# Two share transfers in flight, batch 1's chain ordered ahead, its rows scaled by ScalarE

## The chip, the cores and the metric

The kernel runs on the 8 NeuronCores of one Trainium2 chip. Each core has its own two batches and a copy of all weights; no core waits for another. The metric is the device time of the slowest core, in microseconds (us). TensorE is called PE here, VectorE DVE, ScalarE ACT, GpSimd POOL and SyncE, which issues the transfers, SP.

## The reference

Post-norm layer: attention, then a mixture of experts, each with a residual and a layer norm. It is cut here to what is computed; softmax, einsum and the rest are float32.

```python
# x: (16, 512, 128); 16 heads of 8; experts: 8, hidden 256, top 2
q, k, v = x @ Wq.T + bq, x @ Wk.T + bk, x @ Wv.T + bv
scores = where(chunk_mask, -inf, einsum(q, k) * attn_scale)
x = layernorm(x + softmax(scores) @ v @ Wo.T + bo)
probs = softmax(x @ Wg)                        # per token, 8 experts
top, idx = top_k(probs, 2); top = top / sum(top)
share = sum(one_hot(idx) * top)                # (tokens, 8), two nonzero
h = relu((x * (share > 0)) @ W1[e] + b1[e])
x = layernorm(x + sum_e share[:, e] * (h @ W2[e] + b2[e]))
```

## The kernel before

A core has two batches (b = 0, 1) of 512 tokens. Attention runs head by head; then each batch goes through a chain: transpose and normalise the attention result, project it, add the residual, take the statistics of the layer norm (deviation on POOL), scale the rows, transpose them (rows_T) and split them into a high and a low part (copy_rows on ACT, split_rows on DVE), form the gate's logits, their softmax and top two, and from these the shares (find_top and place_shares on DVE), which are transposed (weights_T) and copied (copy_weights on ACT). spread(b) on SP then writes the shares to DRAM (16 KB) and reads each expert's row back into all 128 partitions: eight transfers of 256 KB, one for each expert e, into the tile sbc.

The experts are computed without gathering: each expert has two units of 128 hidden values, so a batch has 16 units and U runs from 0 to 31. A unit is

- hidden(U), PE: three matmuls of 128x512 (high and low parts),
- relu(U), ACT, from PSUM to hs,
- weigh(U), DVE: hs times the share of the unit's expert (it waits for transfer e of the spread, two units for each transfer),
- high_hidden(U), ACT: the rounded copy,
- low_hidden(U): the difference, on POOL or on DVE (low_on_vector: in batch 0 every third unit, in batch 1 every second),
- experts_out(U), PE: three matmuls of 128x512 that add to the batch's output.

hs has 8 buffers, the rounded copies 6, and hidden 3 PSUM banks. Batch 0's chain and its first five hidden units lie inside attention. Batch 1's chain runs beside the units of batch 0. At the end of a batch come copy_y, tokens_out, the statistics of the second layer norm, its scaling and the store.

Each engine runs its instructions in the order of a list that is written out by hand: plan() puts each stage into a slot, and every engine walks through the slots and runs those stages of a slot that are its own, in the order in which plan() put them in. SLOT_ATTEND (called s below) is the slot after the last score. There is no reordering: a stage that waits holds all behind it on its engine. Semaphores carry the waits between engines.

first_scaled(b, half) scales the rows of the first layer norm: for batch 0 the first half is on POOL; all else, batch 1 among it, is on DVE. The spread's loop of before is

```python
for e in range(E):
    if b:
        sp.wait_ge(hs_done, HU * (b - 1) + HU // E * (e + 1))
    sp.dma_start(sbc[:, e, :],
                 shares[b, e:e + 1, :].broadcast_to([P, T])).then_inc(spread_in[e], 16)
```

Of the kernel before, what the change touches and what calls it, by code (L numbers as in the profile page):

```python
# [78 lines left out]
BEFORE_END = (89, 92, 94, 95, 95)  # L79
LAG = 13  # L80
ROWS_BEFORE = 2
# [13 lines left out]
def plan():  # L95
# [3 lines left out]
    def put(slot, *stage):  # L99
        at.setdefault(slot, []).append(stage)  # L100
# [49 lines left out]

    def expert(U, slot, spread, out):

        split = max(slot + 5, spread + 1 + U % HU)
        put(slot, "hidden", U)
        put(slot, "relu", U)
        put(max(slot + 2, spread), "weigh", U)
        put(split, "high_hidden", U)
        put(split + (2 if low_on_vector(U) else 0), "low_hidden", U)
        if U % HU == 0:
            put(out, "residual", U // HU)  # L160
            put(out, "biases_out", U // HU)
        put(out, "experts_out", U)


    s = SLOT_ATTEND
    first_hidden = [*BEFORE_END, *range(s + 1, s + 1 + 2 * (HU - len(BEFORE_END)), 2)]
    for u in range(HU):
        expert(u, first_hidden[u], s, s + 4 + 2 * u)
    put_values(s, B * NG - 1, (0, 1))
    for piece in range(2, len(VALUE_PIECES)):  # L170
        put(s + 1, "values", 1, NG - 1, piece)
    mix(1, ((s + 1, ("copy_pv", 1)),
            (s + 3, ("token_major", 0)), (s + 3, ("token_major", 1)), (s + 4, ("normalise", 0)), (s + 4, ("normalise", 1)),
            (s + 6, ("channels_T",)), (s + 5, ("copy_oT",)), (s + 7, ("project_out",)), (s + 7, ("first_norm",)),
            (s + 7, ("first_stats", 0)), (s + 9, ("first_stats", 1)), (s + 9, ("first_deviation",)),
            (s + 12, ("first_scaled", 0)), (s + 12, ("first_scaled", 1)), (s + 15, ("rows_T",)),
            (s + 16, ("copy_rows",)), (s + 15, ("split_rows",)), (s + 17, ("logits",)), (s + 17, ("copy_logits",)),
            (s + 19, ("logits_T",)), (s + 19, ("less_max",)), (s + 19, ("exp_logits",)), (s + 19, ("find_top",)),
            (s + 20, ("place_shares",)), (s + 24, ("weights_T",)), (s + 23, ("copy_weights",)), (s + 25, ("spread",))))

# [5 lines left out]

    e = first_hidden[-1] + 2
    y = e + LAG - 2
    finish(0, (y, y, y + 4, y + 4, y + 5, y + 6, y + 5, y + 8, y + 13, y + 9, y + 7))
    for u in range(HU):  # L190
        expert(HU + u, e + 2 * u, s + 25, e + LAG + 2 * u)
    f = e + 2 * HU + LAG - 2
    finish(1, (f, f, f, f + 3, f + 1, f + 3, f + 5, f + 7, f + 2, f + 5, f + 8))
# [3 lines left out]
def moe_attention_kernel(nc, xT_in, x_in, wqk_in, wvo_in, packed_in, w1_in, w2_in, out):  # L197
    PLAN, SLOT_END = plan()
    with ExitStack() as ctx:
# [48 lines left out]
        rstd = sb("rstd", [P, 2, NT])  # L248
        shift = sb("shift", [P, NT // 2])
        y1h = sb("y1h", [P, B, T], F32R)  # L250
        y1l = sb("y1l", [P, B, T], F32R)
# [108 lines left out]
        y1_done = sem("y1_done")  # L360
        y1_pool_done = sem("y1_pool_done")
        y1T_done = sem("y1T_done")
        y1h_done = sem("y1h_done")
# [105 lines left out]
        def _(sp):  # L469
# [61 lines left out]
            def spread(b):  # L531

                sp.wait_ge(scT_copied, b + 1)
                sp.dma_start(shares[b], scT[:, b, :]).then_inc(shares_out[b], 16)
                sp.wait_ge(shares_out[b], 16)
                if b == 0:

                    sp.wait_ge(w_low_done, W_PIECES)
                for e in range(E):
                    if b:  # L540

                        sp.wait_ge(hs_done, HU * (b - 1) + HU // E * (e + 1))
                    sp.dma_start(sbc[:, e, :],
                                 shares[b, e:e + 1, :].broadcast_to([P, T])).then_inc(spread_in[e], 16)
# [148 lines left out]
        def _(pe):  # L693
# [144 lines left out]
            def rows_T(b):  # L838
                pe.wait_ge(y1_pool_done, 1)
                pe.wait_ge(y1_done, 2 * b + 1)  # L840
                take("M", (y1l_done, b + 1))
# [104 lines left out]
        def _(act):  # L946
# [133 lines left out]
            def copy_y(b, half):  # L1080
# [4 lines left out]
                A(ysb[:, at], y_bank(b)[1][:, at], ACT.Identity).then_inc(y_copied, 1)  # L1085

            def second_scaled(b, half):
                if half == 1:
# [4 lines left out]
                    for i in range(NT // 2, NT):  # L1093
# [3 lines left out]

            stages = {"split_own": split_own, "put_rows": put_rows, "place_v": place_v, "split_high": split_high,
                      "copy_pv": copy_pv, "copy_oT": copy_oT, "copy_rows": copy_rows, "copy_logits": copy_logits,
# [20 lines left out]
        def _(dve):  # L1120
# [165 lines left out]
            def second_scaled(b, half):  # L1286
# [7 lines left out]
                if b:  # L1294
# [3 lines left out]

            stages = {"gate_weights": gate_weights, "bias_through": bias_through, "neg_max": neg_max,
                      "normalise": normalise, "first_norm": first_norm, "first_stats": first_stats,  # L1300
# [70 lines left out]
```

## Time and profile before

| | us |
|---|---|
| median of 3 runs | 193.65 (193.38 to 194.61) |
| the profiled execution, its own time | 194.62 |
| its span on the slowest core (core 4) | 192.9 |
| spans of the eight cores | 184.9 to 192.9 |
| busy on core 4: PE / DVE / ACT / POOL | 164.0 / 134.5 / 120.6 / 88.4 |

A busy share is an average over attention and experts, which have different limits; the time around the end is read from the stages behind the last score, from about 114 us on. A span is counted from the core's own first instruction. Where two cores are compared, 4 is the slowest and 5 its neighbour.

### The profile page before, as it was taken

What the parts mean: (1) busy time and instruction counts of PE and PEld (TensorE: products, weight loads), DVE (VectorE), ACT (ScalarE), POOL (GpSimd) and SP (SyncE); (2) the same over time, 40 slices, a digit from 0 to 9 for tenths busy, and PEclk for the clock granted to TensorE, in tenths of its full rate; (3) what the DMA queues carried; (4) which work ended last, traced back from release to release, by engine and by line L of the source; (5) the groups of instructions that cost most, each with busy time, mean ns of one, the idle gap of its engine ahead of it and who ended that gap; (6) DMA issues with size and microseconds to landing.
All of it is one profiled execution on the core that took longest, in us unless ns stands there. A gap on an engine that the chain in (4) does not pass through costs nothing.

```text
span 192.9 us, 3305 instructions; the slowest of 8 cores (184.9 to 192.9 us)
## 1 busy us (share of the span) xinstructions
PE 164.0 (85%) x1023; PEld 111.6 (58%) x1023; DVE 134.5 (70%) x441; ACT 120.6 (63%) x235; POOL 88.4 (46%) x127
## 2 busy tenths in 40 slices
PE   6689888989899998997988988879499939999860
PEld 5477765564655557566444564558366814788630
DVE  7289888687877867859771503989859149789952
ACT  8697696476776768446366692657555529279611
POOL 7676084136556836313343330816513516259612
PEclk9999999999999999999799999999879995599996
DMA  2826837998130300000000018400000293001001
GB/s 51 190 63 176 250 97 231 228 319 232 57 87 0 82 3 0 0 0 3 0 2 2 3 29 229 181 3 0 0 0 0 10 291 142 0 0 54 2 0 54
DMA packets 8689, 14.81 MB, mean 77 GB/s; under 512 B 1680, under 2 KB 2960, under 8 KB 8416
## 3 DMA queue, kind: packets, MB, share of 16 engines
q1 hardware_dynamic: 8672, 14.61, 27.3%
q8 instruction: 8, 0.13, 0.3%
q14 instruction: 9, 0.07, 0.1%
HBM read 10.51 MB, written 3.70 MB: 74 GB/s over the span
## 4 chain that ended last, share of the span: by engine, by line
PE 51%; DVE 14%; issue 10%; DMA 10%; ACT 8%; POOL 4%; SPq 1%; POOLq 1%; ACTq 0%; DVEq 0%
PE ps L793 9%; PE ps L778 9%; PE ps L748 7%; PE ps L878 6%; DMA sbc<-shares 6%; PE ps L896 5%; DVE hs L1280 4%; DVE ps L1165 3%; DMA wqk<-wqk_in 2%; ACT q_full L1017 2%; PE ps L760 2%; PE ps L723 2%; POOL probs L615 2%; DMA shares<-scT 2%; PE ps L762 1%
## 5 line engine op out<-in xcount | busy, mean ns | idle before, releaser
L1165 DVE CUSTOM_DVE_ANT_0 ps<-ps,neg 128x512 f32<-128x512 f32 (+3 forms) x128 | 60.2, 514 | 18.6 <-PE ps L748 18.2
L1027 ACT ACTIVATE probs<-ps 128x512 f32<-128x512 f32 (+1 forms) x96 | 47.8, 530 | 22.9 <-PE ps L778 22.3
L615 POOL TENSOR_SCALAR_AFFINE_SELECT probs<-probs 128x128 f32<-128x128 f32 x64 | 24.6, 406 | 48.9 <-ACT probs L1027 48.9
L676 POOL TENSOR_TENSOR k_head<-hs,k_head 128x512 fp32r<-128x512 f32 x19 | 29.8, 1578 | 30.4 <-ACT k_head L1078 30.4
L778 PE MATMUL ps<-q_full,k_head 128*128 128x512 f32 (+3 forms) x128 | 40.2, 362 | 3.2 <-ACT q_full L1017 3.2
L1280 DVE TENSOR_TENSOR hs<-hs,sbc 128x512 f32<-128x512 f32 x32 | 29.1, 942 | 17.2 <-DMA sbc<-shares 15.5
L748 PE MATMUL ps<-k_head,q_base 128*128 128x512 f32 (+3 forms) x128 | 37.5, 336 | 1.3 <-ACT k_head L1108 1.3
L778 PEld LDWEIGHTS ps<-q_full,k_head 128*128 128x128 f32 x128 | 22.9, 190 | 19.1 <-ACT probs L1027 10.3
L1068 ACT ACTIVATE hs<-ps,packed 128x512 f32<-128x512 f32 x32 | 21.9, 687 | 12.2 <-PE ps L878 12.1
L896 PE MATMUL ps<-k_head,w2h 128*128 128x512 f32 x64 | 26.9, 430 | 2.0 <-DVE k_head L1273 1.0
L793 PE MATMUL ps<-probs,v_aug 128*32 128x256 f32 (+2 forms) x384 | 26.9, 360 | 0.9 <-POOL probs L615 0.7
L1078 ACT ACTIVATE k_head<-hs 128x512 fp32r<-128x512 f32 x32 | 19.8, 626 | 12.4 <-DVE hs L1280 12.3
L748 PEld LDWEIGHTS ps<-k_head,q_base 128*128 128x128 f32 x128 | 22.5, 194 | 2.7 <-DVE q_base L1154 1.7
L1165 DVE DVE_READ_ACCUMULATOR2_ANT smax<- 128x1 f32 x128 | 17.9, 140 | 0.0
L896 PEld LDWEIGHTS ps<-k_head,w2h 128*128 128x128 f32 x64 | 12.8, 201 | 8.3 <-issue 3.6
L878 PE MATMUL ps<-y1h,w1h 128*128 128x512 f32 x32 | 14.3, 447 | 3.2 <-ACT hs L1068 3.2
L793 PEld LDWEIGHTS ps<-probs,v_aug 128*32 128x32 f32 x384 | 8.0, 109 | 11.5 <-issue 6.0
L878 PE MATMUL ps<-y1l,w1h 128*128 128x512 f32 x32 | 13.5, 421 | 0.0
L878 PE MATMUL ps<-y1h,w1l 128*128 128x512 f32 x32 | 13.4, 418 | 0.0
L896 PE MATMUL ps<-k_head,w2l 128*128 128x512 f32 x32 | 13.4, 417 | 0.0
L1273 DVE TENSOR_TENSOR k_head<-hs,k_head 128x512 fp32r<-128x512 f32 x13 | 10.9, 835 | 0.1
L878 PEld LDWEIGHTS ps<-y1h,w1h 128*128 128x128 f32 x32 | 6.5, 204 | 5.9 <-ACT hs L1068 4.1
(129 smaller groups left out, 207.9 us busy)
## 6 DMA issues: line engine op xcount, KB each, us to landing
sbc<-shares SPq DMA_DIRECT2D x16, 256.0 KB, 6.4
stacks<-y1h SPq DMA_DIRECT2D x8, 256.0 KB, 3.4
sbc<-w_in SPq DMA_DIRECT2D x2, 1024.0 KB, 10.1
k_head<-stacks SPq DMA_DIRECT2D x24, 48.0 KB
q_base<-stacks SPq DMA_DIRECT2D x24, 48.0 KB
stacks<-y1l SPq DMA_DIRECT2D x4, 256.0 KB, 3.9
wqk<-wqk_in SPq DMA_DIRECT2D x4, 128.0 KB, 4.5
xT<-xT_in SPq DMA_DIRECT2D x2, 256.0 KB, 4.2
```

The costliest lines, as they stand in the source:

```text
L615: G.affine_select(out=v, in_=v, compare_op=ALU.is_ge, fill=0.0, base=0, pattern=pattern, channel_multiplier=-1).then_inc(causal, 1)
L676: G.tensor_tensor(hs_l[:, U % HB, :], hs[:, U % SB, :], hs_h[:, U % HB, :].bitcast(F32), ALU.subtract).then_inc(hs_l_done, 1)
L748: mm = nc.tensor.matmul(max_bank(n)[1][:, at:at + P * (i + 1)], q_base[:, (NG * b + g) % 3, P * i:P * i + P], k_head[:, h, 0:P * (i + 1)], ...
L778: mm = nc.tensor.matmul(score_bank(n)[:, at:at + T - P * i], k_head[:, GH * g + j, P * i:P * i + P], q_full[:, (NG * b + g) % 2, P * i:T], ...
L793: mm = nc.tensor.matmul(PV[32 * j:32 * j + 32, q:end], v_aug[:, i, head_of(g, j), :], probs[:, n % 2, j, at:at + end - q], start=(piece == ...
L878: mm = nc.tensor.matmul(hidden_bank(U)[1], w[:, at:at + P], y[:, b, :], start=(k == 0), stop=(k == 2))
L896: mm = nc.tensor.matmul(y_bank(b)[1], w[:, C * u:C * u + C], h[:, U % HB, :], start=False, stop=(k == 2 and u == HU - 1))
L1027: A(probs[:, gg % 2, j, at:at + width], score_bank(n)[:, 0:width], ACT.Exp).then_inc(exp_done, 1)
L1068: A(hs[:, U % SB, :], hidden_bank(U)[1], ACT.Relu, bias=b1).then_inc(relu_done, 1)
L1078: A(hs_h[:, U % HB, :], hs[:, U % SB, :], ACT.Identity).then_inc(hs_h_done, 1)
L1165: ins = V.tensor_tensor_reduce(scores, scores, neg[:, T - P * (i + 1):T], 1.0, MASKED, ALU.add, ALU.max, smax[:, GH * g + j, i:i + 1])
L1280: V.tensor_tensor(hs[:, U % SB, :], hs[:, U % SB, :], sbc[:, u // 2, :], ALU.mult).then_inc(hs_done, 1)
```

## The change

Three things. First, in spread, transfer e waits until transfer e - 2 of the same batch has landed, so that two are in flight at a time. Second, batch 1's rows are scaled by ACT (y1 = rstd * z1 + shift1), with the shift -mean * rstd computed in one small DVE instruction (first_shift); the four tensor_scalar instructions on DVE are gone, and rows_T of batch 1 waits for ACT. Third, the slots from s on are written anew: hidden(5) comes behind the last values; the residual and biases of the output have slots of their own; the stages of batch 1's chain have other slots; weigh, high_hidden and low_hidden of each unit have slots of their own, those of batch 0 being earlier and those of batch 1 from s + 37 on; and the end of both batches has new slots.

```diff
+    def expert(U, hidden, weigh, high, out):
+        put(hidden, "hidden", U)
+        put(hidden, "relu", U)
+        put(weigh, "weigh", U)
+        put(high, "high_hidden", U)
+        put(high + low_on_vector(U), "low_hidden", U)
         put(out, "experts_out", U)
...
-            (s + 6, ("channels_T",)), (s + 5, ("copy_oT",)), (s + 7, ("project_out",)), (s + 7, ("first_norm",)),
-            (s + 7, ("first_stats", 0)), (s + 9, ("first_stats", 1)), (s + 9, ("first_deviation",)),
-            (s + 12, ("first_scaled", 0)), (s + 12, ("first_scaled", 1)), (s + 15, ("rows_T",)),
-            (s + 16, ("copy_rows",)), (s + 15, ("split_rows",)), (s + 17, ("logits",)), (s + 17, ("copy_logits",)),
-            (s + 19, ("logits_T",)), (s + 19, ("less_max",)), (s + 19, ("exp_logits",)), (s + 19, ("find_top",)),
-            (s + 20, ("place_shares",)), (s + 24, ("weights_T",)), (s + 23, ("copy_weights",)), (s + 25, ("spread",))))
+            (s + 7, ("channels_T",)), (s + 7, ("copy_oT",)), (s + 9, ("project_out",)), (s + 9, ("first_norm",)),
+            (s + 10, ("first_stats", 0)), (s + 11, ("first_stats", 1)), (s + 12, ("first_deviation",)),
+            (s + 14, ("first_shift",)), (s + 15, ("first_scaled", 0)), (s + 15, ("first_scaled", 1)), (s + 18, ("rows_T",)),
+            (s + 18, ("copy_rows",)), (s + 18, ("split_rows",)), (s + 21, ("logits",)), (s + 21, ("copy_logits",)),
+            (s + 23, ("logits_T",)), (s + 23, ("less_max",)), (s + 23, ("exp_logits",)), (s + 23, ("find_top",)),
+            (s + 25, ("place_shares",)), (s + 28, ("weights_T",)), (s + 28, ("copy_weights",)), (s + 28, ("spread",))))
+    first_hidden = [*BEFORE_END, *range(s + 5, s + 5 + 2 * (HU - len(BEFORE_END)), 2)]
+    for u in range(HU):
+        weigh = max(s - 2 + u, first_hidden[u] + 2)
+        expert(u, first_hidden[u], weigh, max(s, weigh + 1) if u > 2 else s, s + 4 + 2 * u)
+    for u in range(HU):
+        weigh = max(s + 37 + u, s + 29 + 2 * u)
+        expert(HU + u, s + 27 + 2 * u, weigh, weigh + 1, s + 41 + 2 * u)
+    put(s + 39, "residual", 1)
+    put(s + 40, "biases_out", 1)
...
                 for e in range(E):
+                    if e >= 2:
+                        sp.wait_ge(spread_in[e - 2], 16 * (b + 1))
...
             def rows_T(b):
-                pe.wait_ge(y1_pool_done, 1)
-                pe.wait_ge(y1_done, 2 * b + 1)
+                if b:
+                    pe.wait_ge(y1_act_done, B)
+                else:
+                    pe.wait_ge(y1_pool_done, 1)
+                    pe.wait_ge(y1_done, 1)
...
+            def first_scaled(b, half):
+                if b:
+                    act.wait_ge(shift1_done, 1)
+                    act.wait_ge(oT_done, b + 1)
+                    for i in range(2 * half, 2 * half + 2):
+                        ins = A(y1[:, i, :], z1[b][:, i, :], ACT.Identity, bias=shift1[:, i:i + 1], scale=rstd[:, 0, i:i + 1])
+                    ins.then_inc(y1_act_done, 1)
...
             def first_scaled(b, half):
-                if scaled_on_pool(b, half):
+                if b or scaled_on_pool(b, half):
                     return
...
+            def first_shift(b):
+                dve.wait_ge(rstd1_done, b + 1)
+                V.scalar_tensor_tensor(shift1[:, :], mv[:, 0, :, 0], -1.0, rstd[:, 0, :],
+                                       ALU.mult, ALU.mult).then_inc(shift1_done, 1)
```

## Rows read from the trace of the kernel before

**Rows 1.** Spans and granted clock by core, late and early core of a pair.

```profile
core 4: 192.9 us, clock 0.947
core 5: 185.1 us, clock 0.984
```

**Rows 2.** The page, granted TensorE clock of core 4 in 40 slices.

```profile
PEclk9999999999999999999799999999879995599996
```

**Rows 3.** SP's queue, core 4: start, us, issue.

```profile
113.52 4.07 SPq L543 DMA_DIRECT2D sbc<-shares  x8
151.03 4.35 SPq L543 DMA_DIRECT2D sbc<-shares  x8
```

**Rows 4.** SP's queue, core 5.

```profile
112.72 3.66 SPq L543 DMA_DIRECT2D sbc<-shares  x8
147.84 3.69 SPq L543 DMA_DIRECT2D sbc<-shares  x8
```

**Rows 5.** DVE's timeline, core 4: start, us, instruction [idle before <-releaser].

```profile
118.68 5.86 DVE L1280 TENSOR_TENSOR hs<-hs,sbc 128x512 f32<-128x512 f32 x6 [8.39 <-DMA sbc<-shares]
...
157.13 3.58 DVE L1280 TENSOR_TENSOR hs<-hs,sbc 128x512 f32<-128x512 f32 x4 [7.08 <-DMA sbc<-shares]
```

**Rows 6.** DVE's timeline, core 5.

```profile
116.40 5.88 DVE L1280 TENSOR_TENSOR hs<-hs,sbc 128x512 f32<-128x512 f32 x6 [6.98 <-DMA sbc<-shares]
...
123.89 0.34 DVE L1194 RECIPROCAL rsum<-ps 128x32 f32<-128x32 f32 x1
...
126.54 0.69 DVE L1280 TENSOR_TENSOR hs<-hs,sbc 128x512 f32<-128x512 f32 x1
...
132.84 3.03 DVE L1216 TENSOR_SCALAR o_tok<-x_tok,mv,rstd 128x128 f32<-128x128 f32 x4 [0.30 <-POOL rstd L651]
...
142.83 0.91 DVE L1249 TENSOR_TENSOR wsum<-top 128x4 f32<-128x4 f32 x1
...
144.79 0.19 DVE L1264 TENSOR_TENSOR sc<-pick 128x32 f32<-128x32 f32 x1
...
151.03 1.29 DVE L1280 TENSOR_TENSOR hs<-hs,sbc 128x512 f32<-128x512 f32 x2 [4.24 <-DMA sbc<-shares]
...
174.32 2.37 DVE L1273 TENSOR_TENSOR k_head<-hs,k_head 128x512 fp32r<-128x512 f32 x2
```

**Rows 7.** Windows, core 4: busy us (instructions) by engine, clock, DMA, GB/s.

```profile
153.00:155.00 2.00, 2.00 (x10) 1.61 (x9) 0.00 (x0) 0.00 (x0) 0.23 (x1) 1.00 0.83 44
...
157.00:159.00 2.00, 0.00 (x0) 0.00 (x0) 1.87 (x3) 1.14 (x3) 0.43 (x1) 0.99 1.05 406
...
161.00:169.00 8.00, 8.00 (x19) 4.88 (x18) 6.85 (x14) 3.74 (x8) 3.04 (x2) 0.50 0.01 4
```

**Rows 8.** Windows, core 5.

```profile
153.00:155.00 2.00, 1.99 (x7) 1.15 (x7) 2.00 (x3) 1.74 (x4) 0.74 (x1) 1.00 0.93 259
```

**Rows 9.** PE's timeline, core 4.

```profile
138.25 0.89 PE L843 MATMUL ps<-ident,o_tok 128*128 128x128 f32 x4 [2.42 <-issue]
...
159.12 0.79 PE L878 MATMUL ps<-y1h,w1h 128*128 128x512 f32 x1 [3.25 <-ACT hs L1068]
```

**Rows 10.** PE's timeline, core 5.

```profile
135.98 0.63 PE L843 MATMUL ps<-ident,o_tok 128*128 128x128 f32 x4 [2.42 <-issue]
```

**Rows 11.** POOL's timeline, core 5.

```profile
174.53 1.60 POOL L676 TENSOR_TENSOR k_head<-hs,k_head 128x512 fp32r<-128x512 f32 x1 [1.29 <-ACT k_head L1078]
```

**Rows 12.** Transfers of line 543, core 5: from issue to landing.

```profile
DMA to landing us min/median/max: 3.1/5.4/8.3
```

**Rows 13.** ACT's timeline, core 5.

```profile
145.68 0.59 ACT L1060 ACTIVATE scT<-ps 8x512 f32<-8x512 f32 x1 [1.93 <-PE ps L865]
...
167.35 0.79 ACT L1094 ACTIVATE o_tok<-ps,shift,rstd 128x128 f32<-128x128 f32 x2
```

**Rows 14.** The chain of waits, core 5: start, us, what.

```profile
139.97 0.70 PE ps L878 x3
```

**Rows 15.** Transfers of line 543, core 4.

```profile
DMA to landing us min/median/max: 5.1/6.4/7.3
```

More of the change, by code:

```diff
@@ L79 @@
 BEFORE_END = (89, 92, 94, 95, 95)
-LAG = 13
 ROWS_BEFORE = 2
@@ L149, in plan @@
             (89, ("place_shares",)), (91, ("weights_T",)), (91, ("copy_weights",)), (89, ("spread",))))
[L151 to L161, printed above, removed]
+    def expert(U, hidden, weigh, high, out):
[4 more added lines that the diff above has]
+        put(high + low_on_vector(U), "low_hidden", U)
         put(out, "experts_out", U)
     s = SLOT_ATTEND
-    first_hidden = [*BEFORE_END, *range(s + 1, s + 1 + 2 * (HU - len(BEFORE_END)), 2)]
-    for u in range(HU):
-        expert(u, first_hidden[u], s, s + 4 + 2 * u)
     put_values(s, B * NG - 1, (0, 1))
@@ L171, in plan @@
         put(s + 1, "values", 1, NG - 1, piece)
+    put(s + 2, "residual", 0)
+    put(s + 4, "biases_out", 0)
     mix(1, ((s + 1, ("copy_pv", 1)),
             (s + 3, ("token_major", 0)), (s + 3, ("token_major", 1)), (s + 4, ("normalise", 0)), (s + 4, ("normalise", 1)),
[L174 to L179 removed]
+            (s + 7, ("channels_T",)), (s + 7, ("copy_oT",)), (s + 9, ("project_out",)), (s + 9, ("first_norm",)),
[13 more added lines that the diff above has]
+    put(s + 40, "biases_out", 1)
     def finish(b, slots):
@@ L185, in finish @@
             put(slot, name, b, *(x for x in args if x is not None))
[L187 to L192, printed above, removed]
+    y = s + 35
+    finish(0, (y, y, y + 2, y + 2, y + 4, y + 5, y + 5, y + 8, y + 8, y + 9, y + 9))
+    f = s + 72
     finish(1, (f, f, f, f + 3, f + 1, f + 3, f + 5, f + 7, f + 2, f + 5, f + 8))
@@ L249, in moe_attention_kernel @@
         shift = sb("shift", [P, NT // 2])
+        shift1 = sb("shift1", [P, NT])
         y1h = sb("y1h", [P, B, T], F32R)
@@ L361, in moe_attention_kernel @@
         y1_pool_done = sem("y1_pool_done")
+        y1_act_done = sem("y1_act_done")
+        shift1_done = sem("shift1_done")
         y1T_done = sem("y1T_done")
@@ L1096, in second_scaled @@
                     ins.then_inc(out_act_done, 1)
-            stages = {"split_own": split_own, "put_rows": put_rows, "place_v": place_v, "split_high": split_high,
+            stages = {"first_scaled": first_scaled, "split_own": split_own, "put_rows": put_rows, "place_v": place_v, "split_high": split_high,
                       "copy_pv": copy_pv, "copy_oT": copy_oT, "copy_rows": copy_rows, "copy_logits": copy_logits,
@@ L1297, in second_scaled @@
                 scaled(1, last_tiles(0), out_sb, out_done, range(NT // 2))
-            stages = {"gate_weights": gate_weights, "bias_through": bias_through, "neg_max": neg_max,
+            stages = {"first_shift": first_shift, "gate_weights": gate_weights, "bias_through": bias_through, "neg_max": neg_max,
                       "normalise": normalise, "first_norm": first_norm, "first_stats": first_stats,
```

## The prediction, made before the changed kernel was run

> **What bounds the kernel now.** I read the cores first [rows 1]. Core 4 sets the time with 192.9 us, and its clock is lower than that of its neighbour core 5, which needs 185.1 us for the same program. So there are two questions: what both cores wait for, and what only the late one waits for. The slices of core 4 [rows 2] show the granted TensorE clock near half of its full level in two neighbouring slices, about 159 to 169 us.
>
> Then I read the SP queue, because everything before the end hangs on the eight transfers that spread a batch's shares. On core 4 they are issued from 113.52 us for batch 0 and from 151.03 us for batch 1 [rows 3]; on core 5 from 112.72 and 147.84 us [rows 4]. DVE's first multiplication with the shares starts at 118.68 and 157.13 us on core 4 [rows 5] and at 116.40 and 151.03 us on core 5 [rows 6]. Each core's span is therefore a sum of five pieces:
>
> | | first issue | first landing L0 | X: weigh to second issue | landing L1 | tail | span |
> |---|---|---|---|---|---|---|
> | core 5 | 112.72 | 3.68 | 31.44 | 3.19 | 34.07 | 185.1 |
> | core 4 | 113.52 | 5.16 | 32.35 | 6.10 | 35.77 | 192.9 |
>
> Core 4 loses 0.8 us at the start, 4.4 us in landings, 0.9 us in X and 1.7 us in the tail. The landings are the larger part. The windows show how they come about: in 153 to 155 us core 4's transfers, issued 2 us before, move 44 GB/s [rows 7], while core 5, whose eight were issued first, moves 259 GB/s in the same stretch of its own clock [rows 8]; once core 5 is done, core 4 gets 406 GB/s [rows 7]. So eight transfers issued at once by one core stand ahead of its neighbour's first one. The losses of clock follow from it: PE has no work left while it waits, 3.25 us on core 4 before 159.12 us and 2.42 us before 138.25 us [rows 9]; after the longer gap the granted clock is 0.50, that is 1.2 GHz, all through 161 to 169 us [rows 7]. Core 5 has the same 2.42 us gap at 135.98 us [rows 10] and keeps its clock, so such a gap is a risk and no certainty.
>
> In the tail DVE is the bound, not PE: on core 5 it runs from 151.03 us without a stall worth naming to the last subtraction at 174.32 + 2.37 = 176.7 us. Two DVE instructions took 2.37 us there and one alone took 0.69 us [rows 6]; the long ones are those that run beside a POOL subtraction (1.60 us at 174.53) [rows 11].
>
> **The change, part by part.**
>
> *Two transfers at a time.* Transfer e is now issued when e - 2 has landed. The first needs no such wait, so its latency without a rival is that of the least landing on core 5, 3.1 us [rows 12]; I take 3.3 us for a core whose neighbour is quiet. For the late core of a pair, at most two of the neighbour's transfers can stand ahead. At core 4's undisturbed 406 GB/s [rows 7] 256 KB take 0.65 us; two of them less what has passed cost about 0.7 us. So L0 and L1 on core 4 become 4.0 us (bounds 3.1 and the present 5.2 and 6.1). This saves 1.2 + 2.1 = 3.3 us on core 4 and almost nothing on core 5. The price: the later shares land in pairs, some 3.3 to 4 us apart. Units 4 and 5 need transfer 2, at 3.3 to 4 us after the first weigh; DVE arrives there after some 4.8 us (three multiplications, a subtraction, one more, at the 0.98 us each that the first six took [rows 6]). In batch 1 four units need DVE for about 25.7/4 = 6.4 us and two transfers bring their shares, so the pace is covered again. SP has only batch 0's stores behind these waits, and in the old order they go out after 168 us. I cost the waits at zero, with the price once that cover is gone in the rivals.
>
> The Trainium skill speaks against issuing less at once: DMA: Bandwidth & Descriptors, section Anatomy of one DMA, puts about 2.0 us of fixed cost on each transfer of the GpSimd path, so transfers in line hide it and paced ones pay it. By an estimate from that page a pair would need 2.0 + 1.2 = 3.2 us, and four pairs 12.8 us; the sum stays the same, since 3.2 us is below both covers named above. The trace's least landing of 3.1 us agrees with it.
>
> *Rows of batch 1 scaled by ACT.* Removed from DVE: four instructions, 3.03 us on core 5 beside POOL [rows 6]. Added to ACT: four of the kind that took 0.79 us for two [rows 13], 1.5 us. Added to DVE: one small instruction for the shift, 0.16 us, or about 1.2 us if it meets POOL; I take 0.16, because POOL's next subtraction needs ACT's copy, which comes after the shift. But ACT's queue has the copy of unit 8 ahead, and DVE's has unit 8's multiplication ahead of the shift: 1.2 us. Step: 2.8 us instead of 3.07, so -0.3.
>
> The Trainium skill (SBUF — State Buffer, section Who interferes with whom) says that a VectorE instruction with two SBUF inputs contends with a GpSimd instruction that reads SBUF. Our rows agree: 0.69 alone, 2.37 for a contended pair. Work on ACT escapes this, but in the tail the same pairs meet as before.
>
> *The order.* I laid both written orders side by side and followed batch 1 through them with the durations of core 5, from its first multiplication. PE's unit (three 128x512 matmuls) is 0.70 us [rows 14].
> - To the normalisation: old 7.49 us (116.40 to 123.89) [rows 6]. One multiplication fewer stands ahead, and less of POOL: 6.0. But the copy of the attention result on ACT now waits for units 0 to 2, so it comes no earlier. -1.5.
> - To the first norm: one more PE unit ahead of the transposes and of the projection. +1.0.
> - Statistics and deviation: POOL has unit 6's subtraction (up to 1.6 us [rows 11]) ahead of the deviation, and one multiplication on DVE is gone from between. +0.1.
> - Scaled rows: -0.3 (above).
> - Copy of the rows: ACT has two ReLUs and a copy ahead, 1.7 us instead of 1.2. +0.5.
> - Logits to the softmax: ACT waits for unit 11 before it copies the logits. +0.2.
> - Top two and shares: unit 13's multiplication is now between them, +0.6; the 0.91 us of the small sum [rows 6] is a meeting with POOL that may now be missed, -0.35. Together +0.3 (bounds -0.1 and +0.6).
> - Copy of the weights: the old order lets ACT do it right after the transposes, 0.89 us behind the shares (144.79 to 145.68) [rows 6, 13]. The new one has unit 14's copy and unit 16's ReLU ahead of it on ACT, and that copy waits for unit 13's subtraction and unit 14's multiplication on DVE: 0.6 + 0.6 + 0.55 + 0.6. +1.8.
>
> Sum: X becomes 31.4 + 2.1 = 33.5 us. Bounds: 31.4, if DVE meets POOL less often than on the old path, and 35, if each of two meetings costs 0.8 more. So the order does not shorten the chain, in my sum; the last step takes back what the first ones gain. What it does change is that PE has one unit less left when the shares land.
>
> *Tail.* DVE's 16 multiplications, 8 subtractions and batch 0's statistics all still come after L1, so 34.1 us stay (core 5). PE after the landing has 16 + 9 units, 17.5 us, inside DVE's 25.7. PE's gap ahead of the first unit of batch 1: from the transposes of the weights, some 4.9 us before the issue, it has ten units and 2.1 us of small work left, so it is done at issue + 4.2. The unit can start 2.9 us after the landing (multiplication 0.6, copy 0.6, POOL 1.6). The gap is about 2.0 us on core 5 and 2.7 us on core 4, instead of 3.25. I take full clock on core 4 (34.1).
>
> **Sum for core 4:** 113.5 + 4.0 + 33.5 + 4.0 + 34.1 = 189.1 us; core 5 comes to 112.7 + 3.3 + 33.5 + 3.3 + 34.1 = 186.9, slower than now. The profiled run took 194.62 us, 1.7 more than its span, so 190.8. That run is 0.97 us above the median of 193.65; the same ratio from the median gives 189.9. I say 190.3.
>
> **Rivals.**
> 1. *The clock falls in the tail all the same.* For it: a gap of 2.42 us cost core 4 its clock at 138 us. Against: core 5 kept it. Tail 35.8: 192.5.
> 2. *The chain does get shorter,* X at 31.4 or less, because the first steps free DVE before POOL interferes. For it: the first step's 7.49 us are mostly contention. Against: the waits in ACT's queue can be read off the order. 113.5 + 4 + 31.4 + 4 + 34.1 + 1.7 = 188.7.
> 3. *Pacing does not shorten the late core's landing,* for instance because the delay is not the neighbour's depth of queue. Then 113.5 + 5.2 + 33.5 + 6.1 + 35.8 + 1.7 = 195.8.
> 4. *The pace becomes the bound (slower).* Place: unit 4's multiplication of batch 0, ahead of batch 1's normalisation on DVE. It decides from a pair time of 4.8 us. Landings of up to 7.3 us are there with eight in line [rows 15]; at 7 us the chain gets 2.2 us longer on top of rival 3: 198.0.
>
> **How the numbers follow.** Forecast 0.36 (190.3, its own spread 188.8 to 191.5); rival 1 0.24, as the gap lies nearer to the 2.42 us that can cost the clock than to none; rival 2 0.18; rival 3 0.12; rival 4 0.10. About 1% (1.9 us) is what a measurement can tell from no change, so faster means below 191.7 and slower above 195.6. Faster: the forecast, rival 2 and the near side of rival 1, 0.36 + 0.18 + 0.02 = 0.56. Same: the rest of rival 1 and most of rival 3, 0.32. Slower: rival 4 and a little of rival 3, 0.12. The range leaves out rival 4 and the far side of rival 2: 187.5 to 195.8.
>
> **What would show it.** Right: first landings of 3.1 to 4.3 us on all cores, spans of the cores closer together, fast cores no faster than 185; ACT's copy of batch 1's weights some 3 us behind the shares on DVE; PE's clock full after 160 us; DVE busy throughout the tail. Wrong: DVE waiting for transfers 2 to 7; the second issue more than 33.5 + 1 or less than 33.5 - 1 us behind the first multiplication; half clock on the slowest core after its gap.

## The result: slightly slower, and outside the range

The changed kernel took 196.2 us (median, 195.74 to 196.67), the kernel before 194.13 us beside it. The ratio is 1.012, with a 95% interval of 1.0066 to 1.0174. The prediction said 190.3 us, 187.5 to 195.8, and more likely faster than not; the time lies above the range. The profiled execution took 196.44 us. Every ratio here leaves out the executions in which the cores of one die ran longer and at a lower clock than the others.

The cores of the changed kernel, spans and granted TensorE clock; core 4 is again the last one:

```profile
core 0: 188.6 us, clock 0.985
...
core 4: 194.7 us, clock 0.955
core 5: 193.8 us, clock 0.957
...
core 7: 187.7 us, clock 0.992
```

Before, core 5 finished 7.8 us ahead of core 4 [rows 1]; now it is nearly as late. The two cores of each pair (0 and 1, 2 and 3, and so on) have become more alike, 0.9 to 3.1 us apart instead of 3.6 to 7.8, but this pair at the late end. The page's row of slices (granted clock, core 4) shows where:

```profile
PEclk9999999999999999999799999579999998899996
```

The half clock at 159 to 169 us [rows 2] has shrunk to a shorter stretch, the two slices of 8 at 161 to 170 us, and another has come, in the slices around 121 to 131 us, where before there was none.

The chain can be followed on core 4 in three queues. SP, start and time of the issue of each spread; then from issue to landing of these transfers:

```profile
114.79 12.53 SPq L548 DMA_DIRECT2D sbc<-shares  x8
...
155.22 14.04 SPq L548 DMA_DIRECT2D sbc<-shares  x8
```

```profile
DMA to landing us min/median/max: 3.1/4.0/5.2
```

Eight issues took some 4 us before [rows 3] and take 12.5 and 14.0 us with the waits, and the median landing fell from 6.4 us [rows 15] to 4.0. DVE, the same core (start, us, instruction, idle time before it and what ended it):

```profile
119.03 1.89 DVE L1301 TENSOR_TENSOR hs<-hs,sbc 128x512 f32<-128x512 f32 x3 [7.45 <-DMA sbc<-shares]
...
124.79 0.34 DVE L1210 RECIPROCAL rsum<-ps 128x32 f32<-128x32 f32 x1
...
138.54 0.16 DVE L1249 SCALAR_TENSOR_TENSOR shift<-mv,rstd 128x4 f32<-128x4 f32 x1
...
146.79 0.19 DVE L1259 TENSOR_REDUCE lmax<-ps 128x4 f32<-128x32 f32 x1 [1.29 <-PE ps L866]
...
150.27 0.19 DVE L1285 TENSOR_TENSOR sc<-pick 128x32 f32<-128x32 f32 x1
...
159.88 1.90 DVE L1301 TENSOR_TENSOR hs<-hs,sbc 128x512 f32<-128x512 f32 x3 [7.26 <-DMA sbc<-shares]
...
179.24 0.78 DVE L1294 TENSOR_TENSOR k_head<-hs,k_head 128x512 fp32r<-128x512 f32 x1 [1.19 <-ACT k_head L1086]
...
182.42 0.77 DVE L1294 TENSOR_TENSOR k_head<-hs,k_head 128x512 fp32r<-128x512 f32 x1 [1.19 <-ACT k_head L1086]
```

These rows answer to [rows 5] and give the same five pieces as in the prediction. The columns of X are: to the normalisation (rsum), on to the maximum of the logits (lmax), on to the shares (sc), on to the second issue.

| | first issue | L0 | X | parts of X | L1 | tail | span |
|---|---|---|---|---|---|---|---|
| predicted, core 4 | 113.5 | 4.0 | 33.5 | | 4.0 | 34.1 | 189.1 |
| after, core 4 | 114.79 | 4.24 | 36.19 | 5.76 + 22.00 + 3.48 + 4.95 | 4.66 | 34.82 | 194.7 |
| after, core 0 | 113.60 | 3.30 | 33.10 | 5.77 + 18.89 + 3.49 + 4.95 | 3.81 | 34.79 | 188.6 |
| before, core 0 | 112.93 | 4.13 | 31.34 | 7.48 + 17.24 + 3.65 + 2.97 | 3.47 | 33.73 | 185.6 |

Cores 0 and 4 run one program, and all their parts of X agree but one, from the normalisation to the logits: 18.89 us on core 0, 22.00 on core 4. There the clock differs. The windows of core 4 (busy us and instructions of PE, PEld, DVE, ACT, POOL; then the granted clock, DMA, GB/s), and below them the same stretch of core 0:

```profile
120.00:124.00 4.00, 1.88 (x9) 1.55 (x10) 3.90 (x4) 2.07 (x4) 3.26 (x2) 0.83 0.60 134
124.00:128.00 4.00, 4.00 (x8) 2.01 (x8) 2.84 (x7) 1.23 (x2) 1.28 (x1) 0.50 0.60 164
```

```profile
124.00:128.00 4.00, 4.00 (x25) 3.31 (x25) 2.16 (x5) 2.35 (x5) 1.26 (x2) 1.00 0.53 135
```

A clock of 0.50 is the lower level, 1.2 GHz: PE is busy throughout, but only 8 matmuls fall into the 4 us, against 25 on core 0, of which 12 are short transposes. What PE did before is on its timeline, core 4 and then core 0:

```profile
122.12 1.53 PE L821 MATMUL ps<-ident,pv_sb 128*128 128x128 f32 x8 [2.14 <-ACT pv_sb L1047]
```

```profile
120.00 1.09 PE L821 MATMUL ps<-ident,pv_sb 128*128 128x128 f32 x8 [1.23 <-ACT pv_sb L1047]
```

PE stood still for 2.14 us on core 4 and for 1.23 us on core 0, ahead of the transposes of batch 1's attention result. They wait for ACT's copy of that result (pv_sb), and ACT's timeline of core 4 says why the copy is late:

```profile
119.75 1.83 ACT L1086 ACTIVATE k_head<-hs 128x512 fp32r<-128x512 f32 x3 [2.55 <-DVE hs L1301]
121.49 0.58 ACT L1047 ACTIVATE pv_sb<-ps 128x512 f32<-128x512 f32 x1
...
139.20 1.63 ACT L1100 ACTIVATE o_tok<-x_tok,shift,rstd 128x128 f32<-128x128 f32 x4
...
153.16 0.57 ACT L1068 ACTIVATE scT<-ps 8x512 f32<-8x512 f32 x1
```

ACT sits idle until the first share has landed, then copies units 0, 1 and 2, and only then comes the copy that PE waits for. So the chain of batch 1 starts only when batch 0's shares are there, on all cores alike. On cores 2 to 5 the gap was 1.74 to 2.14 us and this part of X 22.0 to 22.9 us; on cores 0, 1, 6 and 7 it was 1.11 to 1.27 us and the part 18.9 to 20.4.

The gap can be computed. From core 4's rows, PE runs out of work at 122.12 - 2.14 = 119.98, 5.19 us after the first issue, and can go on 3.09 us after the first multiplication. So gap = L0 + 3.09 - 5.19 = L0 - 2.1. That gives 1.2 for core 0 (measured 1.23), 1.0 for core 1 (1.12) and 1.8 for core 2 (1.83).

### The profile page after: what moved, and what is told of

It is laid out like the page before. It is cut to its first block, busy times and chain, and to the rows that moved or that the text cites. A ratio compares the mean times of both kernels' runs of the same rounds, so it can differ in the third digit from the quotient of the medians.

```text
span 194.7 us, 3312 instructions; the slowest of 8 cores (187.5 to 194.7 us)
## 1 busy us (share of the span) xinstructions
PE 165.1 (85%) x1023; PEld 112.2 (58%) x1023; DVE 127.7 (66%) x438; ACT 123.1 (63%) x239; POOL 86.0 (44%) x127
## 4 chain that ended last, share of the span: by engine, by line
PE 47%; DVE 18%; issue 12%; ACT 10%; DMA 8%; POOL 1%; SPq 1%; POOLq 1%; ACTq 0%; DVEq 0%
PE ps L783 10%; PE ps L798 10%; PE ps L753 8%; DVE hs L1301 7%; DMA sbc<-shares 5%; DVE ps L1181 3%; PE ps L904 3%; PE ps L717 2%; ACT q_full L1025 2%; DMA xT<-xT_in 2%; PE ps L886 2%; PE ps L765 2%; ACT k_head L1086 2%; PE ps L767 2%; PE ps L728 2%
## 5 line engine op out<-in xcount | busy, mean ns | idle before, releaser
L681 POOL TENSOR_TENSOR k_head<-hs,k_head 128x512 fp32r<-128x512 f32 x19 | 27.1, 1430 | 37.4 <-ACT k_head L1086 37.2
L1301 DVE TENSOR_TENSOR hs<-hs,sbc 128x512 f32<-128x512 f32 x32 | 25.5, 827 | 19.2 <-DMA sbc<-shares 14.7
L783 PEld LDWEIGHTS ps<-q_full,k_head 128*128 128x128 f32 x128 | 22.9, 190 | 19.0 <-ACT probs L1035 10.3
L1294 DVE TENSOR_TENSOR k_head<-hs,k_head 128x512 fp32r<-128x512 f32 x13 | 11.8, 911 | 4.9 <-ACT k_head L1086 4.7
L886 PE MATMUL ps<-y1l,w1h 128*128 128x512 f32 x32 | 13.0, 408 | 0.0
```

The source lines that it names most:

```text
L681: G.tensor_tensor(hs_l[:, U % HB, :], hs[:, U % SB, :], hs_h[:, U % HB, :].bitcast(F32), ALU.subtract).then_inc(hs_l_done, 1)
L783: mm = nc.tensor.matmul(score_bank(n)[:, at:at + T - P * i], k_head[:, GH * g + j, P * i:P * i + P], q_full[:, (NG * b + g) % 2, P * i:T], ...
L886: mm = nc.tensor.matmul(hidden_bank(U)[1], w[:, at:at + P], y[:, b, :], start=(k == 0), stop=(k == 2))
L1301: V.tensor_tensor(hs[:, U % SB, :], hs[:, U % SB, :], sbc[:, u // 2, :], ALU.mult).then_inc(hs_done, 1)
```

## The experiments

**Pacing alone.** The kernel before, with only this:

```diff
 for e in range(E):
+    if e >= 2:
+        sp.wait_ge(spread_in[e - 2], 16 * (b + 1))
```

> The kernel before with one edit: each share transfer waits for the one two places ahead. Theory (the pacing shortens the first landing of late cores and costs nothing; what slowed the full change is the new order): first landings of 3.1 to 4.7 us on all cores as after the change instead of 3.2 to 6.3, and a time 1 to 2% below before, ratio 0.98 to 0.99. Rival (the paced transfers themselves slow it): DVE waits for a transfer after the first, ratio 1.00 or above.

Measured: ratio 0.9801 to the kernel before (0.974 to 0.9863). Spans of 182.1 to 186.8 us, L0 3.2 to 4.5 and L1 3.2 to 3.9 us on all cores, X 31.4 us (30.3 on two cores), tail 33.7 to 33.8. DVE and PE of core 4:

```profile
116.44 5.88 DVE L1282 TENSOR_TENSOR hs<-hs,sbc 128x512 f32<-128x512 f32 x6 [6.66 <-DMA sbc<-shares]
...
151.32 3.59 DVE L1282 TENSOR_TENSOR hs<-hs,sbc 128x512 f32<-128x512 f32 x4 [4.47 <-DMA sbc<-shares]
```

```profile
136.03 0.63 PE L845 MATMUL ps<-ident,o_tok 128*128 128x128 f32 x4 [2.42 <-issue]
```

DVE runs six multiplications of batch 0 and four of batch 1 without a wait between them, so the pace is covered. Only on core 0, with a first landing of 4.45 us, did it wait 0.42 us for the third transfer, ahead of unit 4. The two parts of the change have opposite signs: pacing gains 2.0%, and from 0.9801 to 1.012 the rest (the order and ACT's scaling) costs 3.3%, some 6 us. Set beside the slowest core here (core 2, first issue at 114.88, span 186.8), core 4 of the changed kernel loses 0.9 us in L0, 4.8 in X, 1.1 in L1 and 1.1 in the tail.

**The new order without pacing.** The changed kernel without the two lines of above.

> The changed kernel without the wait between share transfers, all eight at once. Theory (the order costs, the pacing helps): the landings of late cores go back to 5 to 6 us, PE's gap ahead of the attention transposes grows from 2 to 3 or 4 us, ratio to before 1.02 to 1.03. Rival (pacing costs): ratio at or below 1.00.

Measured: ratio 1.0286 (1.0195 to 1.0377). The second landings were 3.2 to 3.6 us, better than expected for eight in line, perhaps because the cores had drifted apart, which is not shown. The landings of batch 0 did the harm, the first up to 6.42 us on core 5. PE of core 0:

```profile
123.58 1.97 PE L819 MATMUL ps<-ident,pv_sb 128*128 128x128 f32 x8 [4.59 <-ACT pv_sb L1045]
```

The gap was 4.59 us there, 4.41 on core 5 and 3.22 on core 3, with X of 39.2, 37.4 and 36.3 us; on core 6 a gap of 2.36 us went with an X of 38.7. Cores 1, 4 and 7, with gaps up to 1.5 us, had 33.2, but core 2, with one of 1.31 us, had 34.6. For core 5, L0 - 2.1 gives 4.3. For core 0, with an L0 of 4.43 us, it gives only 2.3: there the second transfer was late as well, DVE waited 2.16 us for it ahead of unit 2, and the copy of unit 2 stands ahead of the copy that PE waits for. So the new order makes the kernel pay twice for a late landing, and pacing shields it from that.

**The attention result copied first.** The changed kernel, with its copy put one slot earlier:

```diff
-    mix(1, ((s + 1, ("copy_pv", 1)),
+    mix(1, ((s, ("copy_pv", 1)),
```

That puts the copy ahead of the copies of units 0 to 2 on ACT.

> The changed kernel with the copy of batch 1's last attention result ahead of the copies of units 0 to 2 on ACT, so that it no longer waits for the first shares. Theory (this wait opens a gap of 1.1 to 2.1 us on PE before the transposes, after which four of eight cores ran 6 us at half clock, which makes X 36.2 instead of 33.1 us): the gap goes to about 0.7 us, all cores keep the clock there, X about 33 us or less on all cores, 3 us less on the slowest core than the change, ratio to before 0.99 to 1.00. Rival (X is long because of the waits further down in ACT's queue): X stays above 35 us on some cores, ratio 1.01.

Measured: ratio 1.0033 (0.9991 to 1.0075), a little above what was expected. All cores kept their full clock from 112 to 150 us, and X was 33.2 to 34.1 us on all eight. PE of core 4:

```profile
116.94 1.09 PE L821 MATMUL ps<-ident,pv_sb 128*128 128x128 f32 x8
...
123.11 0.66 PE L829 MATMUL ps<-ident,o_tok 128*128 128x128 f32 x4 [1.75 <-DVE o_tok L1212]
```

The wait ahead of the transposes is gone, and a gap of 1.75 us has come one step later, where PE waits for the normalisation on DVE. There it cost no clock. Where the clock was full anyway, the early copy shortens nothing: X was 33.1 to 33.2 us with the late copy on cores 0 and 7, and is 33.2 to 34.1 us with the early one. So the copy's place in ACT's queue costs X up to 3 us, and all of it through the clock.

**The gap filled.** The changed kernel with nine matmuls of 128x512 that nobody reads, in token_major(1, 0), the stage of the transposes of batch 1's attention result:

```diff
+if b and half == 0:
+    pe.wait_ge(exp_done, SLOT_ATTEND)
+    for n in range(9):
+        nc.tensor.matmul(ST[0], ident_r[:, :], y1h[:, 0, :], start=True, stop=True)
```

> The changed kernel with nine matmuls of 128x512 that nobody reads put on PE into its gap ahead of the attention transposes of batch 1; no wait is shortened. Theory (the loss is the clock that follows the gap, not the gap): full clock from 116 to 132 us on all cores, X about 33 us on all, ratio to before 0.99 to 1.00. Rival (the gap's own length, or the order behind it, is the loss): X as in the change on the slow cores, ratio 1.01 or more.

Measured: ratio 0.9956 (0.9916 to 0.9996), 1.6% below the changed kernel's. PE of core 2, and its window:

```profile
119.75 2.26 PE L816 MATMUL ps<-y1h,ident_r 128*128 128x512 f32 x9
121.85 1.03 PE L825 MATMUL ps<-ident,pv_sb 128*128 128x128 f32 x8
```

```profile
124.00:128.00 4.00, 4.00 (x21) 3.30 (x22) 2.83 (x7) 2.73 (x6) 1.30 (x1) 1.00 0.64 166
```

Nothing comes earlier: the copy still waits for the landing. Only PE is kept busy, the clock stays full, and X is 33.1 to 34.2 us. This separates the two effects of the wait. The idle time itself costs little, the clock after it costs 3 us. On cores 2 to 4 the filling even held the transposes back by 0.5 to 0.8 us. Some cores still lost about 1 us after the later gap of 2.2 us ahead of rows_T.

**ACT's scaling in the old order.** The kernel before with pacing, ACT's scaling, and the shift at s + 12:

```diff
-            (s + 12, ("first_scaled", 0)), (s + 12, ("first_scaled", 1)), (s + 15, ("rows_T",)),
+            (s + 12, ("first_shift",)), (s + 12, ("first_scaled", 0)), (s + 12, ("first_scaled", 1)), (s + 15, ("rows_T",)),
```

> The kernel before with the paced transfers and with batch 1's rows scaled by ACT, in the old order (the small shift instruction stands where the rows were scaled on DVE). Theory (ACT scaling takes 1.6 us instead of 3.0 beside POOL, so PE's gap of 2.42 us ahead of the rows' transposes falls to 1.2 us or less, and the chain gets 1.2 us shorter): X 30.2 us instead of 31.4, ratio to before 0.970 to 0.977. Rival (ACT's queue delays the scaling or what follows it, or another wait ends last): X stays at 31.4 us, ratio 0.98 as with the pacing alone.

Measured: ratio 0.978 (0.9711 to 0.985), the same as pacing alone. DVE, ACT and PE of core 3:

```profile
132.72 1.23 DVE L1249 SCALAR_TENSOR_TENSOR shift<-mv,rstd 128x4 f32<-128x4 f32 x1 [0.30 <-POOL rstd L656]
```

```profile
133.98 1.65 ACT L1100 ACTIVATE o_tok<-x_tok,shift,rstd 128x128 f32<-128x128 f32 x4 [2.08 <-DVE shift L1249]
```

```profile
135.68 0.66 PE L851 MATMUL ps<-ident,o_tok 128*128 128x128 f32 x4 [2.24 <-ACT o_tok L1100]
139.07 0.63 PE L859 MATMUL ps<-y1h,wg_r 128*8 128x512 f32 x2 [1.34 <-DVE y1l L1254]
```

Here the shift met POOL's subtraction (1.27 us from 132.66) and took 1.23 us instead of 0.16, on all eight cores. PE's gap ahead of the rows shrank from 2.42 only to 2.24 us, and a second one of 1.34 us came ahead of the logits. From the normalisation to the logits it took 18.0 us, 0.8 more than with pacing alone. Scaling on ACT is worth nothing in the old order.

**The copy of the weights right behind the shares,** on top of the copy of the attention result first:

```diff
-            (s + 25, ("place_shares",)), (s + 28, ("weights_T",)), (s + 28, ("copy_weights",)), (s + 28, ("spread",))))
+            (s + 25, ("place_shares",)), (s + 28, ("weights_T",)), (s + 26, ("copy_weights",)), (s + 28, ("spread",))))
```

> The changed kernel with two stages of ACT's list moved: the copy of the attention result ahead of the copies of units 0 to 2, and the copy of batch 1's weights ahead of unit 14's copy and unit 16's ReLU. Theory (each wait in ACT's in-order list counts in full): from the shares on DVE to the issue 3.1 us instead of 4.95, so X 32.0 us instead of 33.8, about 1.8 us less than with the first move alone, ratio to before 0.993 to 0.997. Rival (something else ends last there, such as the transposes on PE behind unit 16): 4.5 us or more from the shares to the issue, ratio 1.00.

Measured: ratio 0.9893 (0.9844 to 0.9942). ACT of core 1, and DVE:

```profile
145.03 0.57 ACT L1068 ACTIVATE scT<-ps 8x512 f32<-8x512 f32 x1
```

```profile
144.12 0.19 DVE L1285 TENSOR_TENSOR sc<-pick 128x32 f32<-128x32 f32 x1
```

The copy is 0.91 us behind the shares; in the changed kernel it is 153.16 - 150.27 = 2.89 us. From the shares to the issue it takes 2.96 us instead of 4.95, and X is 31.2 to 32.0 us on seven cores. On core 3 it is 33.5: a gap of 1.89 us ahead of the transposes of the normalised result, where most cores have 1.75, was followed by half clock. The tail gave part of the gain back: 35.7 to 36.2 us, not the 34.8 or 35.8 of the changed kernel. DVE's subtractions on core 1 wait for ACT's copies five times there, 4.4 us in all.

**The subtraction on DVE one slot later.** The same with:

```diff
-        put(high + low_on_vector(U), "low_hidden", U)
+        put(high + low_on_vector(U) * (2 if U >= HU else 1), "low_hidden", U)
```

> As the kernel with two moved stages, and in batch 1 the subtractions on DVE stand two slots behind the copy they need instead of one, as in the old order. Theory (the tail grew from 33.8 to 34.8 us because DVE waits 0.7 to 1.2 us for ACT ahead of five subtractions): tail 33.8 us, ratio 0.988 to 0.992. Rival (the tail is bound by DVE's meetings with POOL, and less idling only makes more of them): tail stays at 34.8 us.

Measured: ratio 0.9768 (0.9721 to 0.9815). The waits of DVE on core 1 in 160 to 190 us (total us, times, longest), without this edit and with it:

```profile
DVE k_head L1294 <- ACT k_head L1086: 3.8, 4, 1.2
```

```profile
DVE k_head L1294 <- ACT k_head L1086: 0.7, 1, 0.7
```

The tail is 33.6 to 33.9 us on all cores, that of the kernel before where its clock held. So the distance of one slot between ACT's copy and DVE's subtraction of it was the loss in the tail. Two cores (1 and 5) had the gap of 1.87 us ahead of the transposes of the normalised result and lost 1.3 us to half clock behind it. With all three taken away, the new order comes to 0.9768, where pacing alone in the old order has 0.9801: it gains nothing that can be measured.

**The wait made in the old order.** Pacing alone, and the copies of units 1 and 2 ahead of the copy of the attention result:

```diff
-        put(split, "high_hidden", U)
+        put(SLOT_ATTEND + 1 if U in (1, 2) else split, "high_hidden", U)
```

> The kernel before with the paced transfers and one thing of the new order: the copies of units 1 and 2 stand ahead of the copy of the attention result on ACT. PE, DVE, POOL and SP run the same list as with the pacing alone. Theory (this order is what makes the chain wait for the first shares and opens PE's gap): the attention result is copied 1 to 1.5 us later, PE's gap ahead of its transposes grows by as much to 1.2 to 2.4 us, and cores where it is above 1.7 us lose 3 us to half clock: ratio 0.985 to 1.00 instead of 0.980. Rival (the gap needs the moved hidden unit too, or DVE is what the chain waits for there): X 31.4 us on all cores, ratio 0.980.

Measured: ratio 0.9762 (0.9698 to 0.9826), no slower than pacing alone. The profiled execution took 193.28 us, where those behind the ratio took 188.75 to 189.69, so its spans are not used. In it the gap appeared, 1.07 to 2.09 us on seven cores. PE of core 7:

```profile
121.06 1.72 PE L818 MATMUL ps<-ident,pv_sb 128*128 128x128 f32 x8 [1.84 <-ACT pv_sb L1041]
```

Core 7 had X 36.0 us after it, but cores 0 and 1, with gaps of 2.0 and 2.1 us, had 33.2, with 18.9 and 18.7 us from the normalisation to the logits instead of 17.2. Core 5, with a gap of 1.77 us, lost no clock behind it. So the gap can be made this way, but the time of the kernel doesn't show its price, and only core 7 paid it in full, in an execution that was long for other reasons too. That counts against a strict form of the theory: the gap makes the lower clock possible, not certain. Whether the executions behind the ratio had the gap is not known; in the profiled one DVE waited for the third transfer too, up to 1.44 us on six cores.

**Other depths of the pacing,** in the old order: four, and one in flight.

```diff
+                    if e >= 4:
+                        sp.wait_ge(spread_in[e - 4], 16 * (b + 1))
```

> The kernel before with one edit: each share transfer waits for the one four places ahead, so four are in flight. Theory (a late core's first transfer stands behind what its neighbour has in line, so the landing grows with that depth): first landings of the late cores 4 to 5 us, between the 3.1 to 4.5 of depth two and the 5.1 to 6.3 of depth eight; ratio to before 0.985 to 0.995. Rival (any pacing breaks the jam, the depth does not matter): landings and ratio as with two, 0.980.

```diff
+                    if e >= 1:
+                        sp.wait_ge(spread_in[e - 1], 16 * (b + 1))
```

> The kernel before with each share transfer waiting for the one just ahead, one in flight. Theory (first landings are as good as with two, but a transfer now lands only every 3.2 us, slower than DVE takes two units in the first stretch of batch 0): first landings 3.1 to 3.6 us, DVE waits for transfers 1 and 2, 1.5 to 3 us longer to the normalisation, ratio 0.985 to 1.00. Rival (one in line is enough, as DVE is never ahead): ratio 0.980 or below.

Measured: four 0.9831 (0.9772 to 0.9891), one 0.9896 (0.9832 to 0.996). Four can't be told from two in time; its first landings were 3.2 to 4.8 us, and those of one 3.1 to 4.5. With one, DVE waits inside the units, as on core 2:

```profile
119.21 1.29 DVE L1282 TENSOR_TENSOR hs<-hs,sbc 128x512 f32<-128x512 f32 x2 [1.91 <-DMA sbc<-shares]
122.64 1.68 DVE L1282 TENSOR_TENSOR hs<-hs,sbc 128x512 f32<-128x512 f32 x2 [2.13 <-DMA sbc<-shares]
```

The normalisation came 8.7 to 9.4 us after the first multiplication instead of 7.5, and the tail was 35.2 to 36.6 us. A pair of units' shares then takes 3.2 to 3.4 us from one multiplication to the next, more than DVE's work for it. This is the mechanism of the prediction's fourth rival, at a depth that the change doesn't have. The Trainium skill (DMA: Bandwidth & Descriptors, Anatomy of one DMA) puts about 2.0 us of fixed cost on each transfer of the GpSimd path; the median landing with one in flight was 3.2 us on this core, on SP's queue, of which 256 KB at 406 GB/s [rows 7] are 0.65 us; the trace agrees that most of it is not the moving.

**All gaps filled.** The kernel with the three repairs and 1, 6 and 8 unread matmuls ahead of the transposes of the attention result, of its normalised form, and of the rows. And the old order with pacing and the eight ahead of the rows:

```diff
+if b:
+    pe.wait_ge(z1_done, B)
+    for n in range(8):
+        nc.tensor.matmul(ST[0], ident_r[:, :], y1h[:, 0, :], start=True, stop=True)
```

> The changed kernel with the two stages of ACT moved and DVE's subtractions two slots behind, and 15 matmuls that nobody reads put into PE's gaps ahead of three of batch 1's transposes (attention, normalised result, rows). Theory (what is left of the loss is clock in the 1.75 and 2.2 us gaps, about 1.1 us on three of eight cores): full clock through the chain on all cores, X 31.2 to 32.0 us everywhere, ratio to before 0.970 to 0.975. Rival (the filling delays the transposes as much as the clock gives): ratio 0.977 as without it.

> The kernel before with paced transfers and eight matmuls that nobody reads in PE's 2.42 us gap ahead of the rows' transposes of batch 1. Theory (that gap costs about 1 us of clock on some cores): X 31.4 us on all cores, 0.3 to 0.5% below the pacing alone, ratio 0.975 to 0.980. Rival (no gain where the slowest core is set by its start and landing): ratio 0.980.

Measured: 0.971 (0.9659 to 0.9761) and 0.9756 (0.9712 to 0.98). The page's clock row of the first one's core 7, the slowest:

```profile
PEclk9999999999999999999889999999999999999996
```

The clock was full from 112 to 172 us on all eight cores, with X of 31.2 to 32.0 us. Both ratios are the lowest of their orders, but the intervals overlap with those without the filling, so the last half per cent is not shown. In the old order two cores lost clock all the same, after first landings of 4.9 and 5.0 us and gaps of 0.95 and 1.10 us ahead of the attention transposes, which this run doesn't fill; DVE also waited 1.25 and 1.12 us for the third transfer on these two. The best of all, 0.971, beats both kernels.

## Why the prediction was wrong

**The step that failed** is a price that the prediction put at nothing in the first step of its order, "to the normalisation": the clock that PE loses while the copy of the attention result is waited for. The prediction read the two queues rightly: that copy on ACT now waits for units 0 to 2, "so it comes no earlier". The step's own length was right too, 5.8 us for 6.0. But it took the 1.5 us on DVE and did not ask what PE does until that copy comes. The order had taken hidden units from in front of the transposes, so PE had nothing left. With the predicted L0 of 4.0 the gap is 4.0 - 2.1 = 1.9 us, and behind gaps of that size cores 2 to 5 ran at half clock. Its price is +3.1 us in X on core 4 (22.00 against 18.89), of the 5.6 us by which the span missed. That the clock and not the wait is the price is shown by the filled gap: X comes back to 33.1 to 34.2 us and the time down by 1.6%, to a median of 192.5 us, inside the predicted range. The copy first brings X back as well, and the time down by 0.9%; its interval just meets that of the changed kernel.

The trace of before held that price, on a core that the prediction did not read. PE of core 4 before, at the same transposes:

```profile
121.15 1.09 PE L816 MATMUL ps<-ident,pv_sb 128*128 128x128 f32 x8 [1.18 <-ACT pv_sb L1039]
```

It ran dry at 119.97, 6.45 us after its first issue, 1.26 us later than in the new order, and went on 2.47 us after the first multiplication [rows 3, 5], 0.6 us sooner. So in the old order the gap is L0 - 4.0: none on core 5, 1.2 us on core 4. But core 3 had an L0 of 6.02 us. PE of core 3 before, and its window:

```profile
121.75 1.82 PE L816 MATMUL ps<-ident,pv_sb 128*128 128x128 f32 x8 [2.12 <-ACT pv_sb L1039]
```

```profile
124.00:128.00 4.00, 4.00 (x7) 1.85 (x7) 3.93 (x6) 0.35 (x1) 2.27 (x2) 0.50 0.00 0
```

There a gap of 2.12 us is followed by half clock, and X was 34.81 us instead of 31.3. The prediction weighed the clock twice, in the tail and at 138 us, and not at this place.

**Landings:** right. L0 of 3.1 to 4.2 and L1 of 3.2 to 4.7 us; core 4 had 4.24 and 4.66 for 4.0 and 4.0. Together +0.9 us, inside the bounds. Rival 3 is refuted, and pacing by itself gives 2.0%. Rival 4 did not occur on any core of the changed kernel. At its place, unit 4, DVE did wait for the third transfer in the old order with two in flight, on cores whose first landing was late: 0.42 us on one core with pacing alone, and up to 1.25 us on three cores of the run with the gap ahead of the rows filled. The cover that the prediction saw there is thin. The 3.1 us that the prediction sets beside its estimate for a pair is the landing of a single transfer.

**X without the clock:** right as a sum, 33.1 us on core 0 for 33.5. Normalisation 5.77 for 6.0; from there to the logits +1.65 for +1.5 (the first norm, statistics, scaling, copy of the rows, logits together); shares -0.16 for +0.3; copy of the weights +1.98 for +1.8, and moving that copy by two slots took exactly this back. Rival 2, a shorter chain, did not occur. The shift took 0.16 us in the new order, as taken, and 1.23 beside POOL in the old one, near the 1.2 named. That agrees with the Trainium skill (SBUF — State Buffer, Who interferes with whom), by which a VectorE instruction with two SBUF inputs contends with a GpSimd one that reads SBUF.

**Tail:** 34.8 us for 34.1, +0.7. Rival 1 came in part: PE of core 4 had a gap of 1.66 us ahead of the first expert output behind the landing, not the 2.7 foreseen, and ran at half clock behind it, but for some 3.4 us (estimated from the mean of 0.57 below), where it had been 8 and more [rows 7]:

```profile
163.05 0.47 PE L904 MATMUL ps<-k_head,w2h 128*128 128x512 f32 x1 [1.66 <-ACT k_head L1086]
```

```profile
163.00:167.00 4.00, 3.95 (x11) 3.16 (x12) 3.93 (x9) 1.54 (x3) 2.47 (x2) 0.57 0.48 113
```

That cost nothing, as core 0 has the same tail at full clock; rival 1 would have given 35.8. What made the tail longer are the subtractions on DVE, which wait for ACT's copies four times, 0.7 to 1.2 us each, 3.8 us in all on core 4, for a tail 1.1 us longer than the 33.7 of core 0 before. On cores 6 and 7 the tail was 35.8 us, at full clock: DVE waited 0.53 and 0.24 us for batch 1's second transfer there, and the multiplication behind the wait met POOL. The prediction had put such waits at zero; neither core is the slowest. The prediction kept DVE's tail because its instructions were the same, and did not look at the distance in slots between each and the copy it reads. The run with that distance doubled gives 33.6 to 33.9.

**Start:** the first issue came at 114.79 us for 113.5, +1.3. It is at 111.3 to 114.9 us on the cores of the old order with pacing too, and up to 115.3 in others, so it goes with the execution and not with the change. It can't be foretold core by core.

The five together, 1.3 + 0.2 + 2.7 + 0.7 + 0.7 = 5.6 us, are the miss of the span. Without the clock's 3.1 us it would have been 2.5.

**What stays open:** why one gap costs the clock and another of the same size doesn't. The run that made the gap in the old order lost nothing in its ratio. And no run puts the hidden units back in front of the transposes in the new order, so their share in the gap is read from the queues (1.3 us of work) and not measured.

## What to carry to other kernels

When an order is rewritten, follow each engine's queue to the point where it runs dry, the one that isn't the bound too: the moved copy and the moved hidden units cost nothing on ACT or DVE, and 3 us on PE. Read every core of the trace of before, as the outlier here, core 3, showed what a gap at this place can cost. And separate the parts of a bundled change before judging it: two lines of pacing were worth 2%, and the rest of it took 3% back.

## What the runs showed of the hardware

- The more transfers of 256 KB each core has in flight, the later the first landing of the late core of a pair. With eight it was up to 6.0 us before and 6.4 us in the new order without pacing, and in every pair of before one core's was 1.3 to 1.8 us later than the other's. With four in flight it was at most 4.8 us, with two at most 4.0 to 5.1, by the run, and with one 4.5. Most of the gain comes with the first halving. That it is the neighbour's transfers, and not those of other cores, that stand ahead is inferred and not tested.
- Gaps of PE ahead of the transposes of the attention result: in the changed kernel those of 1.1 to 1.3 us mostly left the clock at its full level (one core of four lost 1.5 us), and those of 1.74 to 2.14 us were followed by 1.2 GHz on four cores of four. Without pacing those of 1.2 to 1.5 us did harm on one core of four (1.31 us, 1.5 us lost), and the four of 2.4 us and more all did. In the kernel before 1.5 and 1.6 us did none and 2.12 us cost 3.5 us. One step later, ahead of the transposes of the normalised result, 1.73 to 1.77 us cost nothing on any core, and 1.87 to 1.90 us cost 1.3 us on three cores of five. Ahead of the rows' transposes 2.42 us cost the clock on some cores only, and then about 1 us of time.
- Matmuls that nobody reads, in PE's idle time ahead of work that is waited for, paid for themselves: 2.26 us of them on a waiting PE made the kernel 1.6% faster.
- A DVE instruction on 128x4 elements went from 0.16 to 1.23 us when it met a POOL instruction of 1.27 us.
